# Attention and mixture-of-experts block: a fifth buffer for turned probability blocks, the output copy ahead of the short exponentials, and the stacking DMAs on ScalarE's queue

## The chip, the cores and the metric

The kernel runs on one core of a Trainium2 chip. The metric is the device time of one execution in microseconds (us). In the text PE is TensorE, DVE is VectorE, ACT is ScalarE, POOL is GpSimd, and SP is the engine that only issues DMAs and waits. A name with a q behind it (SPq, ACTq) in a row is that engine's instruction queue, where its DMA issues show.

## The reference, cut to what matters

```
xn  = layernorm(x)                                   # x: [2, 1024, 128]
q   = rope(xn @ wq.T)          per head              # 16 heads of 64
lat = xn @ w_kv_down.T                               # latent of 64
k   = rope(lat @ w_k_up.T);  v = lat @ w_v_up.T      # per head
p   = softmax(causal(q @ k.T / 8))                   # 1024 x 1024 per head and batch
att = concat_heads(p @ v) @ wo.T
ffn = sum_e combine[:, e] * (silu(xn @ up_e) @ down_e) + silu(xn @ s_up) @ s_down   # 16 experts, top 4
out = x + att + ffn
```

All of it is in float32. The kernel folds `w_v_up` and `wo` into one matrix per head (`mix`), so that the probabilities multiply the latent itself and one projection per head pair follows.

## The kernel before, in words

**Stages.** Up to 48 us the inputs are loaded, normalised and projected, and the routing weights are formed. From there to about 117 us the experts run. The rest is attention, and the change touches that alone.

**Steps.** Attention is a loop of 64 steps (`GRPS`). Step k treats two heads (one pair) and two blocks of 128 query rows each: a long one with 8, 7, 6 or 5 blocks of 128 keys (k mod 4 = 0, 1, 2, 3) and a short one with 1, 2, 3 or 4. So every step has nine key blocks per head. Four steps make a pair, two pairs make a unit of four heads, and eight units make the kernel (`UNITS`); a unit is eight steps.

**What one step passes through.** PE multiplies queries with keys (`scores`, L385), long rows first and short rows later. DVE adds the mask and takes row maxima (`row_max`, L771). ACT takes exponentials in place with their row sums (`softmax_exp`, L592). The nine blocks per head must then be turned, since the product with the latent contracts over keys. The first five blocks of the long rows are turned by DVE in 32 x 32 pieces (`turn_fast`, L784), and sixteen DMAs per two steps, issued by SP, put the pieces in place (`exchange`, L238). The other four are turned by PE (`turn_slow`, L409) into PSUM, and ACT copies them to SBUF (`copy_slow`, L495, tile `slowT`, two copies of 128 x 512 per step). PE then multiplies turned probabilities with the latent (`products`, L424), ACT copies the result to `oT` (`copy_output`), PE projects it (`project`, L435), ACT scales the projection by the reciprocal row sums (`scale_rows`, tile `scaled`), and POOL adds it to the accumulator (`add_head`, L854).

**Lag.** The products of a step come four loop turns after its exponentials (`LAG = 4`), and its projection one more. `slowT` has four buffers, and `copy_slow(k)` writes buffer k mod 4. It therefore waits for `products(k - 4)`, and these are the last thing that PE does in loop turn k.

**Orders, all written out by hand.** Every engine runs its instructions in order. PE in loop turn k: `long_scores(k+1)`, `project(k-5)`, `turn_slow(k)`, one rotary piece (`rotary`, L331 for queries, L333 and L334 for keys), `short_scores(k+1)`, `products(k-4)`. ACT in loop turn k: `scale_rows(k-5)`, the two long exponentials of step k+1, `copy_slow(k)` twice, the two short exponentials of step k+1, `copy_output(k-4)`. The rotary piece waits until the first half of `scale_rows(k-5)` has freed its PSUM bank, `turn_slow(k)` waits for all exponentials of step k, and `short_scores` waits for DVE's maxima of the long rows.

**Stacks.** The rotated queries and keys of a unit lie with 32 rows per head half. Before a pair of heads can be multiplied, four DMAs of 256 KB (`stack`, L226) put its rows into `qk`. There are two such groups of four per unit. For units 1 to 7 SP issues them between its exchanges: the first pair's in SP's loop turn 8n - 3, the second pair's in turn 8n - 1. PE needs them for `long_scores(8n)` and `long_scores(8n + 4)`. The eight stacks of unit 0 come before the loop. An exchange waits for the products that last read its destination, which end with an odd loop turn.

Of the kernel before, what the change touches and what calls it, by code (L numbers as in the profile page):

```python
# [7 lines left out]
f32 = mybir.dt.float32  # L8
# [6 lines left out]
P = 128  # L15
B, S, D = 2, 1024, 128
HEADS, HD, LAT = 16, 64, 64
# [3 lines left out]
UNITS = B * QUADS  # L21
HALF = HD // 2
# [8 lines left out]
LONG, SHORT = [7, 6, 5, 4], [0, 1, 2, 3]  # L31
RING = 8
LAG = 4
PAIRS = 2
GRPS = 4 * PAIRS * UNITS
FAST = 5
SLOW = 4


def unit_of(k):  # L40
    return k // 8
# [15 lines left out]
PIECES = 8  # L57
# [25 lines left out]
STACK = 16 * 4  # L83
# [3 lines left out]
def block_kernel(nc, x, wq, w_down, w_kup, w_vup, wo, gate, e_up, e_down, s_up, s_down,  # L87
                 c_rope, c_ident, c_mask, c_sel, c_lower, out):
    ctx = ExitStack()
    with ctx:  # L90
        def sb(name, shape, dt, into=ctx):
            return into.enter_context(nc.sbuf_tensor(name, shape, dt))
# [20 lines left out]
        qk = [sb(f"qk{p}", [P, 2, S], f32) for p in range(PAIRS)]  # L113
# [7 lines left out]
        roped = [roped0, sb("roped1", [P, 2, 2, S], f32)]  # L121
# [29 lines left out]
        prob_s = [[sb(f"prob_s{s}{a}", [P, TB], f32) for a in range(2)] for s in range(2)]  # L151
        zig = [sb(f"zig{s}", [P, 4, 2, 2, FAST, 32], f32) for s in range(2)]
        fastT = [sb(f"fastT{s}", [P, 4, 2, 2, FAST, 32], f32) for s in range(2)]
        slowT = [sb(f"slowT{s}", [P, 2, SLOW, P], f32) for s in range(4)]
        oT = [sb(f"oT{s}", [P, 2 * P], f32) for s in range(2)]
        scaled = [sb(f"scaled{s}", [P, 2, 2, P], f32) for s in range(2)]

        ps = ctx.enter_context(nc.psum_tensor("ps", [P, 8, TB], f32))
# [21 lines left out]
        def quad_rows(weights, t):  # L180
# [12 lines left out]
        long_done, short_done, max_done, exp_done, rden_done = map(  # L193
            sem, "long_done short_done max_done exp_done rden_done".split())
        slow_pe, slow_act, zig_done, pv_done, o_done, proj_pe, scaled_done, ad_done = map(
            sem, "slow_pe slow_act zig_done pv_done o_done proj_pe scaled_done ad_done".split())
        rope_pe, rope_dve, rot_done, stored = map(sem, "rope_pe rope_dve rot_done stored".split())
        in_fast = [sem("in_fast0"), sem("in_fast1")]
        in_qk = [sem("in_qk0"), sem("in_qk1")]
# [5 lines left out]
        @block.sync  # L205
        def _(sp):
            x_tiles = x.rearrange("b (i p) d -> p (b i) d", p=P)
            for half in range(2):
                tiles = slice(QB * half, QB * half + QB)
                sp.dma_start(acc[:, tiles, :], x_tiles[:, tiles, :]).then_inc(in_x[half], 16)  # L210
            sp.dma_start(wk_raw[:, :, 0, :], w_kup.rearrange("(c p) l -> p c l", p=P)).then_inc(in_wk, 16)
            sp.dma_start(lower[:], c_lower).then_inc(in_consts, 16)
            sp.dma_start(mask_raw[:], c_mask).then_inc(in_consts, 16)
            sp.dma_start(sel_raw[:], c_sel).then_inc(in_consts, 16)
            sp.dma_start(down[:, 0:ECH, :], e_down.rearrange("(c f) i h -> (f i) c h", f=2)).then_inc(in_exp, 16)
            sp.dma_start(down[:, ECH:, :], s_down.rearrange("(c p) h -> p c h", p=P)).then_inc(in_exp, 16)
            sp.dma_start(up[:, E * EI:], s_up).then_inc(in_exp, 16)
            sp.dma_start(up[:, 0:E * EI].rearrange("p (e i) -> p e i", i=EI),
                         e_up.rearrange("e h i -> h e i")).then_inc(in_exp, 16)
            sp.dma_start(rope[:], c_rope).then_inc(in_rope, 16)  # L220

            def stack(n, p):
                for a in range(2):
                    for t in range(2):
                        head, at = 2 * p + a, HD * a + HALF * t
                        sp.dma_start(qk[p][at:at + HALF, :, :],  # L226
                                     roped[n % 2][HALF * head:HALF * head + HALF, :, t, :]).then_inc(in_qk[p], 16)

            def exchange(j):

                s = j % 2
                sp.wait_ge(zig_done, 4 * j + 4)
                if j >= 2:
                    sp.wait_ge(pv_done, 2 * (j - 1))
                for turn_ in range(4):
                    for qi in range(4):
                        ki = (qi + turn_) % 4
                        sp.dma_start(fastT[s][32 * ki:32 * ki + 32, qi],  # L238
                                     zig[s][32 * qi:32 * qi + 32, ki]).then_inc(in_fast[s], 16)

            sp.wait_ge(rot_done, PIECES)
            for p in range(PAIRS):
                stack(0, p)

            out_tiles = out.rearrange("b (i p) d -> p (b i) d", p=P)
            for k in range(-1, GRPS):
                n = unit_of(k + 3)
                if (k + 3) % 8 == 0 and 1 <= n < UNITS:
                    sp.wait_ge(rot_done, PIECES * (n + 1))
                    stack(n, 0)  # L250
                n = unit_of(k + 1)
                if (k + 1) % 8 == 0 and 1 <= n < UNITS:
                    sp.wait_ge(short_done, 2 * 8 * n)
                    stack(n, 1)
                if k >= 0 and k % 2:
                    exchange(k // 2)
                if k == GRPS // 2 + LAG + 3:
                    sp.wait_ge(ad_done, GRPS)
                    sp.dma_start(out_tiles[:, 0:QB, :], acc[:, 0:QB, :]).then_inc(stored, 16)

            sp.wait_ge(ad_done, 2 * GRPS)
            sp.dma_start(out_tiles[:, QB:, :], acc[:, QB:, :]).then_inc(stored, 16)
            sp.wait_ge(stored, 32)


# [2 lines left out]
        def _(pe):  # L268
# [144 lines left out]
            def products(k):  # L413
                s, first = k // 2 % 2, QB * (unit_of(k) // QUADS)
                pe.wait_ge(slow_act, 2 * k + 2)
                pe.wait_ge(in_fast[s], SWAPS * (k // 4 + 1))
                if k:
                    pe.wait_ge(scaled_done, 4 * k)
                turned = [(0, kb, None) for kb in range(FAST)] + [(r, kb, n) for n, (r, kb) in enumerate(slow_blocks(k))]
                for at, (r, kb, n) in enumerate(turned):  # L420
                    for a in range(2):
                        to = ps[HD * a:HD * a + HD, 6, (r // 2) * P:(r // 2 + 1) * P]
                        probs = fastT[s][:, :, k % 2, a, kb, :] if n is None else slowT[k % 4][:, a, n, :]
                        last = nc.tensor.matmul(to, lat[:, first + kb, :], probs, start=(at == 0),  # L424
                                                stop=(at == len(turned) - 1))
                last.then_inc(pv_done, 1)

            def project(k):
                m0 = unit_of(k) % QUADS * 2 + pair_of(k)
                pe.wait_ge(o_done, k + 1)  # L430
                pe.wait_ge(rope_dve, min(k + LAG + 1 + LATER, PIECES * UNITS))
                for c in range(2):
# [8 lines left out]
            for w in range(PASSES):  # L441
                for k in range(PASS_CH + DOWN_LAG):
                    if k < PASS_CH:
                        c = k % ECH
# [17 lines left out]
                    if d >= 0:  # L462
                        c = d % ECH
# [8 lines left out]

            for k in range(-1, GRPS + LAG + 1):
                if 0 <= k and k + 1 < GRPS:
                    long_scores(k + 1)
                if k >= LAG + 1:
                    project(k - LAG - 1)
                if 0 <= k < GRPS:
                    turn_slow(k)
                for e in pieces_at(k):  # L480
                    if k >= LAG + 1:
                        pe.wait_ge(scaled_done, 4 * (k - LAG - 1) + 2)
# [10 lines left out]
        def _(act):  # L493
            def copy(dst, src, scale=1.0):
                return nc.scalar.activation(dst, src, ACT.Copy, scale=scale)  # L495
# [68 lines left out]
            for w in range(PASSES):  # L564
                for k in range(PASS_CH):
# [2 lines left out]
                        act.wait_ge(down_pe, w * PASS_CH + k - ECH + 1)  # L568
                    nc.scalar.activation(hid[:, k % ECH, :], ps[:, k % 2, :], ACT.Silu).then_inc(silu_act, 1)  # L569

            def copy_output(k):
                act.wait_ge(pv_done, k + 1)
                if k >= 2:
                    act.wait_ge(proj_pe, 2 * (k - 1))
                copy(oT[k % 2][:], ps[:, 6, 0:2 * P]).then_inc(o_done, 1)
# [18 lines left out]

            def copy_slow(k, a):
                act.wait_ge(slow_pe, 2 * k + a + 1)
                if k >= 4:
                    act.wait_ge(pv_done, k - 3)
                copy(slowT[k % 4][:, a], ps[:, 4 + a, :].rearrange("p (c n) -> p c n", c=SLOW)).then_inc(slow_act, 1)

            for k in range(-1, GRPS + LAG + 1):
                if k >= LAG + 1:
                    scale_rows(k - LAG - 1)
                if k + 1 < GRPS:
                    softmax_exp(k + 1, 0)
                    softmax_exp(k + 1, 1)
                if 0 <= k < GRPS:
                    copy_slow(k, 0)
                    copy_slow(k, 1)
                if k + 1 < GRPS:  # L610
                    softmax_exp(k + 1, 2)
                    softmax_exp(k + 1, 3)
                if LAG <= k < GRPS + LAG:
                    copy_output(k - LAG)

# [285 lines left out]
```

## Time and profile before

| | us |
|---|---|
| runs: median of 3 (lowest, highest) | 651.29 (650.45, 657.31) |
| the profiled execution, its own time | 647.46 |
| its span | 645.6 |
| PE busy in the span | 546.1 |
| DVE busy | 412.5 |
| ACT busy | 397.6 |
| POOL busy | 194.0 |

The profile is of one execution. Its span is the stretch from the first to the last instruction, and what lies around it makes up the rest of its own time. Busy time counts an engine's own instructions; waits, branches and DMA issues are not in it. The chain of waits follows the work that ended last back from the end: at each step to what released it. A releaser behind an arrow (`<-ACT oT L495`) is what ended an idle time of the engine that is named in front.

### The profile page before, as it was taken

Reading aid. Unit: us, or ns where it says so; the run is one execution under the profiler, and the core shown is the slowest. Engines: PE = TensorE matmul, PEld = TensorE weight load, DVE = VectorE, ACT = ScalarE, POOL = GpSimd, SP = SyncE. Lnnn points to the kernel's source line nnn. Section 1 sums busy time; section 2 is a strip of 40 time slices with the busy share of each in tenths; the row PEclk is TensorE's granted clock in tenths of the full one; section 3 lists DMA queues with packets and bytes.
Section 4 is the critical chain, followed back from the end, with each engine's and each line's share of the span. In section 5 each row is a group of like instructions: output and inputs, shape, how many; then the busy total and the mean of one; then the engine's idle time right before and its main releaser. Section 6 shows DMA issues by size and latency. Waiting matters only on the chain.

```text
span 645.6 us, 13816 instructions
## 1 busy us (share of the span) xinstructions
PE 546.1 (85%) x4907; PEld 390.7 (61%) x4914; DVE 412.5 (64%) x921; ACT 397.6 (62%) x1036; POOL 194.0 (30%) x271
## 2 busy tenths in 40 slices
PE   2999999777898989898988888898989898889764
PEld 2667676545566656666666666666666666556553
DVE  6677364587667767766667676767676776566400
ACT  2652222556676766766777677666776777878632
POOL 3035040022333333333343333333333332112212
PEclk9899999988999999999999999999999999999888
DMA  9200033034653564356336633664366336643331
GB/s 282 82 2 0 1 66 65 2 81 104 147 129 81 123 157 99 83 135 154 89 84 152 147 89 85 154 144 121 87 149 145 94 85 158 157 103 89 84 81 34
DMA packets 41620, 66.52 MB, mean 103 GB/s; under 512 B 13632, under 2 KB 20688, under 8 KB 41424
## 3 DMA queue, kind: packets, MB, share of 16 engines
q1 hardware_dynamic: 38992, 64.20, 42.0%
q10 hardware_dynamic: 2560, 1.45, 0.7%
q8 instruction: 39, 0.64, 0.4%
q14 instruction: 29, 0.24, 0.1%
HBM read 5.84 MB, written 1.05 MB: 11 GB/s over the span
## 4 chain that ended last, share of the span: by engine, by line
PE 68%; ACT 20%; issue 7%; DVE 3%; DMA 1%; ACTq 0%; POOLq 0%; SPq 0%; POOL 0%; DVEq 0%
PE ps L424 22%; PE ps L409 10%; ACT prob_s L592 10%; PE ps L385 9%; PE ps L435 7%; ACT slowT L495 6%; PE ps L331 4%; PE ps L450 4%; PE ps L468 4%; ACT oT L495 3%; PE ps L333 1%; PE ps L334 1%; DVE prob_l L771 1%; DMA acc<-x 1%; PE ps L347 1%
## 5 line engine op out<-in xcount | busy, mean ns | idle before, releaser
L771 DVE CUSTOM_DVE_ANT_0 prob_l<-ps,mask 128x1024 f32<-128x1024 f32 (+3 forms) x128 | 126.0, 1022 | 106.3 <-PE ps L385 106.3
L385 PE MATMUL ps<-qk 64*128 64x512 f32 (+3 forms) x768 | 159.6, 520 | 9.0 <-DVE negmax L771 8.5
L854 POOL TENSOR_TENSOR acc<-acc,scaled 128x256 f32<-128x256 f32 x128 | 93.4, 730 | 214.1 <-ACT scaled L495 209.1
L592 ACT ACTIVATE prob_l<-prob_l,negmax 128x1024 f32<-128x1024 f32 (+3 forms) x128 | 126.1, 999 | 13.2 <-DVE negmax L771 13.2
L495 ACT ACTIVATE slowT<-ps 128x512 f32<-128x512 f32 x128 | 69.4, 593 | 86.2 <-PE ps L424 86.2
L495 ACT ACTIVATE scaled<-ps,rden 128x128 f32<-128x128 f32 x256 | 73.1, 368 | 56.6 <-PE ps L435 56.6
L845 POOL TENSOR_TENSOR roped<-prod 128x256 f32<-128x256 f32 x64 | 46.5, 726 | 195.6 <-DVE prod L662 195.6
L385 PEld LDWEIGHTS ps<-qk 64*128 64x128 f32 x768 | 63.5, 186 | 65.9 <-issue 49.6
L435 PE MATMUL ps<-mix,oT 64*128 64x128 f32 x512 | 46.1, 299 | 64.6 <-ACT oT L495 64.6
L784 DVE STREAM_TRANSPOSE zig<-prob_l 128x640 f32<-128x640 f32 x128 | 100.2, 821 | 0.0
L435 PEld LDWEIGHTS ps<-mix,oT 64*128 64x128 f32 x512 | 33.7, 187 | 95.3 <-ACT oT L495 95.3
L424 PE MATMUL ps<-fastT,lat 128*64 128x128 f32 x1280 | 86.1, 282 | 5.6 <-ACT scaled L495 5.6
L424 PEld LDWEIGHTS ps<-fastT,lat 128*64 128x64 f32 x1280 | 70.5, 139 | 32.8 <-issue 31.1
L771 DVE CUSTOM_DVE_ANT_0 prob_s<-ps,mask 128x128 f32<-128x128 f32 (+3 forms) x128 | 57.1, 482 | 41.3 <-PE ps L385 41.3
L662 DVE TENSOR_TENSOR prod<-ps,rope 128x1024 f32<-128x1024 f32 x64 | 76.7, 1198 | 0.0
L592 ACT ACTIVATE prob_s<-prob_s,negmax 128x128 f32<-128x128 f32 (+3 forms) x128 | 70.5, 559 | 0.8 <-DVE negmax L771 0.8
L424 PE MATMUL ps<-slowT,lat 128*64 128x128 f32 x1024 | 68.5, 277 | 0.0
L424 PEld LDWEIGHTS ps<-slowT,lat 128*64 128x64 f32 x1024 | 59.9, 140 | 0.0
L409 PE MATMUL ps<-ident,prob_s 128*128 128x128 f32 x320 | 55.2, 283 | 0.0
L569 ACT ACTIVATE hid<-ps 128x512 f32<-128x512 f32 x32 | 19.1, 597 | 50.1 <-PE ps L452 39.1
L846 POOL TENSOR_TENSOR roped<-prod 128x256 f32<-128x256 f32 x64 | 46.5, 726 | 0.0
L791 DVE TENSOR_TENSOR hid<-hid,ps 128x512 f32<-128x512 f32 x32 | 22.0, 686 | 34.1 <-ACT hid L569 33.9
(121 smaller groups left out, 584.0 us busy)
## 6 DMA issues: line engine op xcount, KB each, us to landing
fastT<-zig SPq DMA_DIRECT2D x512, 80.0 KB, 2.1
qk<-roped SPq DMA_DIRECT2D x64, 256.0 KB, 4.3
acc<-x SPq DMA_DIRECT2D x2, 512.0 KB, 5.3
rope<-c_rope SPq DMA_DIRECT2D x1, 1024.0 KB, 11.1
out<-acc SPq DMA_DIRECT2D x2, 512.0 KB, 3.3
wq_raw<-wq ACTq DMA_DIRECT2D x1, 512.0 KB, 6.4
wo_raw<-wo ACTq DMA_DIRECT2D x1, 512.0 KB, 7.4
sel_raw<-c_sel SPq DMA_DIRECT2D x1, 512.0 KB, 7.1
```

The lines of the kernel that those rows point to most:

```text
L385: mm = nc.tensor.matmul(to, qk[p][half, 0, rows], qk[p][half, 1, lo:hi], start=True, stop=True)
L409: last = nc.tensor.transpose(ps[:, 4 + a, n * P:(n + 1) * P], row_sb(k, r + a)[:, kb * P:(kb + 1) * P], ident[:])
L424: last = nc.tensor.matmul(to, lat[:, first + kb, :], probs, start=(at == 0), stop=(at == len(turned) - 1))
L435: last = nc.tensor.matmul(ps[:, 7 - a, c * P:(c + 1) * P], oT[k % 2][half, c * P:(c + 1) * P], mix[half, m0, :], start=True, stop=True)
L495: return nc.scalar.activation(dst, src, ACT.Copy, scale=scale)
L592: nc.scalar.activation(row, row, ACT.Exp, bias=negmax[:, col:col + 1], scale=-1.0, accum_out=den[:, col:col + 1]).then_inc(exp_done, 1)
L662: nc.vector.tensor_tensor(prod[:, e % 2], halves_.unsqueeze(2).broadcast_to([P, 2, 2, QW]), rope[:, :, quarter(e)].unsqueeze(1).broadcast_ ...
L771: nc.vector.tensor_tensor_reduce(row_sb(k, r), row_ps(k, r), mask[:, S - width:], -1.0, 3e38, ALU.add, ALU.min, accum_out=negmax[:, col:co ...
L784: nc.vector.transpose(zig[k // 2 % 2][:, :, k % 2, a].rearrange("p c b n -> p b c n"), row_sb(k, a)[:, 0:FAST * P].rearrange("p (b c n) -> ...
L845: nc.gpsimd.tensor_tensor(to[:, 0, :], x1[:, 0, :], x2[:, 1, :], ALU.subtract)
L846: nc.gpsimd.tensor_tensor(to[:, 1, :], x2[:, 0, :], x1[:, 1, :], ALU.add).then_inc(rot_done, 1)
L854: nc.gpsimd.tensor_tensor(rows, rows, scaled[k % 2][:, a], ALU.add).then_inc(ad_done, 1)
```

## The change

Three edits. `slowT` gets `SLOTS = LAG + 1 = 5` buffers, and `copy_slow(k)` waits for `products(k - 5)` instead of `products(k - 4)`. In ACT's loop `copy_output(k-4)` moves from the end of the turn to a place ahead of the two short exponentials of step k+1. The stacks of units 1 to 7 leave SP's loop and go to ACT's: the first pair's group stands at the head of ACT's loop turn 8n - 2, the second pair's at the head of turn 8n, both ahead of `scale_rows`. Unit 0's stay on SP. At the end SP also waits for all stacks to have landed.

```diff
+SLOTS = LAG + 1
-        slowT = [sb(f"slowT{s}", [P, 2, SLOW, P], f32) for s in range(4)]
+        slowT = [sb(f"slowT{s}", [P, 2, SLOW, P], f32) for s in range(SLOTS)]
@@ SP
             for k in range(-1, GRPS):
-                n = unit_of(k + 3)
-                if (k + 3) % 8 == 0 and 1 <= n < UNITS:
-                    sp.wait_ge(rot_done, PIECES * (n + 1))
-                    stack(n, 0)
-                n = unit_of(k + 1)
-                if (k + 1) % 8 == 0 and 1 <= n < UNITS:
-                    sp.wait_ge(short_done, 2 * 8 * n)
-                    stack(n, 1)
                 if k >= 0 and k % 2:
                     exchange(k // 2)
...
+            for p in range(PAIRS):
+                sp.wait_ge(in_qk[p], STACK * UNITS)
             sp.wait_ge(stored, 32)
@@ PE, products
-                        probs = fastT[s][:, :, k % 2, a, kb, :] if n is None else slowT[k % 4][:, a, n, :]
+                        probs = fastT[s][:, :, k % 2, a, kb, :] if n is None else slowT[k % SLOTS][:, a, n, :]
@@ ACT
+            def stack(n, p):
+                for a in range(2):
+                    for t in range(2):
+                        head, at = 2 * p + a, HD * a + HALF * t
+                        act.dma_start(qk[p][at:at + HALF, :, :],
+                                      roped[n % 2][HALF * head:HALF * head + HALF, :, t, :]).then_inc(in_qk[p], 16)
...
             def copy_slow(k, a):
                 act.wait_ge(slow_pe, 2 * k + a + 1)
-                if k >= 4:
-                    act.wait_ge(pv_done, k - 3)
-                copy(slowT[k % 4][:, a], ...
+                if k >= SLOTS:
+                    act.wait_ge(pv_done, k - SLOTS + 1)
+                copy(slowT[k % SLOTS][:, a], ...
             for k in range(-1, GRPS + LAG + 1):
+                n = unit_of(k + 2)
+                if (k + 2) % 8 == 0 and 1 <= n < UNITS:
+                    act.wait_ge(rot_done, PIECES * (n + 1))
+                    stack(n, 0)
+                n = unit_of(k)
+                if 0 < k < GRPS and k % 8 == 0:
+                    act.wait_ge(short_done, 2 * 8 * n)
+                    stack(n, 1)
                 if k >= LAG + 1:
                     scale_rows(k - LAG - 1)
...
+                if LAG <= k < GRPS + LAG:
+                    copy_output(k - LAG)
                 if k + 1 < GRPS:
                     softmax_exp(k + 1, 2)
                     softmax_exp(k + 1, 3)
-                if LAG <= k < GRPS + LAG:
-                    copy_output(k - LAG)
```

## Rows read from the trace of the kernel before

**Rows 1.** Stretch: busy us of PE, PEld, DVE, ACT, POOL; granted clock, DMA share, GB/s.
```profile
160.00:290.00 130.00, 114.03 (x1134) 81.36 (x1134) 91.32 (x199) 90.06 (x245) 47.03 (x66) 1.00 0.52 120
```

**Rows 2.** Waits from 160 to 600 us: us in total, times, longest us.
```profile
ACT slowT L495 <- PE ps L424: 79.4, 57, 2.3
...
PE ps L435 <- ACT oT L495: 55.9, 56, 1.4
```

**Rows 3.** Chain of waits, 355 to 490 us: start us, us, what (sixteen steps apart).
```profile
359.48 2.14 PE ps L424 x36
...
485.75 2.14 PE ps L424 x36
```

**Rows 4.** Chain of waits, 382 to 416 us.
```profile
382.92 2.14 PE ps L424 x36
...
386.23 1.19 ACT prob_s L592 x4
...
387.74 0.71 PE ps L435 x8
388.46 1.02 PE ps L409 x8
...
389.99 1.06 PE ps L385 x4
...
394.35 1.40 ACT prob_s L592 x4
...
398.32 0.42 PE ps L385 x4
...
402.05 0.76 ACT prob_s L592 x4
...
412.36 0.90 PE ps L331 x4
```

**Rows 5.** Timeline, PE's long scores: start us, us, then [idle before <- releaser].
```profile
384.97 1.35 PE L385 MATMUL ps<-qk 64*128 64x512 f32 x8
...
393.09 1.99 PE L385 MATMUL ps<-qk 64*128 64x512 f32 x8
...
432.75 1.77 PE L385 MATMUL ps<-qk 64*128 64x512 f32 x8
```

**Rows 6.** Timeline of ACT and DVE, 385 to 396 us.
```profile
385.15 1.08 ACT L495 ACTIVATE slowT<-ps 128x512 f32<-128x512 f32 x2 [1.52 <-PE ps L424]
...
387.31 0.38 ACT L495 ACTIVATE oT<-ps 128x256 f32<-128x256 f32 x1
...
388.57 1.14 ACT L495 ACTIVATE scaled<-ps,rden 128x128 f32<-128x128 f32 x4 [0.88 <-PE ps L435]
...
395.11 1.23 DVE L771 CUSTOM_DVE_ANT_0 prob_l<-ps,mask 128x1024 f32<-128x1024 f32 x1 [1.52 <-PE ps L385]
```

**Rows 7.** Timeline of SP's DMA issues: one group of stacks, one exchange.
```profile
347.87 3.42 SPq L226 DMA_DIRECT2D qk<-roped  x4
...
432.91 10.65 SPq L238 DMA_DIRECT2D fastT<-zig  x16
```

**Rows 8.** All stacks (tile qk): ns min/median/max of an issue, then us to landing.
```profile
L226 SPq DMA_DIRECT2D qk<-roped x64: 586/633/2504, 90.3 to 554.0; - x64
...
DMA to landing us min/median/max: 3.1/4.3/6.2
```

**Rows 9.** Timeline of ACT's own DMA issues at the kernel's start.
```profile
1.23 1.26 ACTq L506 DMA_DIRECT2D wd_raw<-w_down  x2
...
4.33 0.46 ACTq L510 DMA_DIRECT2D wv_raw<-w_vup  x1
4.82 1.28 ACT L513 ACT_TABLE_LOAD   x1 [4.82 <-issue]
```

**Rows 10.** Timeline of SP's DMA issues at the kernel's start.
```profile
0.74 1.08 SPq L210 DMA_DIRECT2D acc<-x  x2
...
3.14 2.10 SPq L212 DMA_DIRECT2D lower<-c_lower  x1
```

More of the change, by code:

```diff
@@ L596, in copy_slow @@
                 act.wait_ge(slow_pe, 2 * k + a + 1)
-                if k >= 4:
-                    act.wait_ge(pv_done, k - 3)
-                copy(slowT[k % 4][:, a], ps[:, 4 + a, :].rearrange("p (c n) -> p c n", c=SLOW)).then_inc(slow_act, 1)
+                if k >= SLOTS:
+                    act.wait_ge(pv_done, k - SLOTS + 1)
+                copy(slowT[k % SLOTS][:, a], ps[:, 4 + a, :].rearrange("p (c n) -> p c n", c=SLOW)).then_inc(slow_act, 1)
             for k in range(-1, GRPS + LAG + 1):
+                n = unit_of(k + 2)
[6 more added lines that the diff above has]
+                    stack(n, 1)
                 if k >= LAG + 1:
```

## Prediction

> **What bounds the kernel now.** I read the busy times by stretch first. From 160 to 290 us PE is busy for 114.03 of 130 us, ACT for 90.06, DVE for 91.32, POOL for 47.03, and the granted clock is 1.00, which is the 2.4 GHz level [rows 1]. So PE is the fullest engine, there is no clock to gain, and the reader should see that 12% of PE's time is still free.
>
> The waits say where that time lies. From 160 to 600 us PE sits before the projection for 55.9 us in 56 waits, each ended by ACT's `oT` copy, and ACT sits before its `slowT` copies for 79.4 us, each ended by PE's products [rows 2]. Two engines wait for each other in a ring.
>
> The chain of waits gives the ring's length. Sixteen steps separate 359.48 and 485.75 us, so a step takes 126.27 / 16 = 7.89 us [rows 3]. One turn, in order of time [rows 4]: products 2.14 us to 385.06; the two `slowT` copies, after which the short exponentials start at 386.23, that is 1.17; the exponentials, 0.76, 1.19 or 1.40 by width (mean of first and last 1.08); 0.32 from their end at 387.42 until the projection starts at 387.74 (the `oT` copy); projection 0.71; turning 1.02; a rotary piece, 0.51 (389.48 to 389.99) for keys and 0.90 for queries, mean 0.70; short scores 0.42 to 1.06, mean 0.74. The sum is 2.14 + 1.17 + 1.08 + 0.32 + 0.71 + 1.02 + 0.70 + 0.74 = 7.88. The ring is the step, to a hundredth.
>
> PE's long scores are the one part of its work outside the ring: they run during ACT's stretch. They take 1.35 to 1.99 us [rows 5], mean 1.67, and start 0.09 before the products' end, so they add 1.58. PE's own work is then 2.14 + 1.58 + 0.71 + 1.02 + 0.70 + 0.74 = 6.89 us per step. That leaves 1.00 us of idle per step, which is the 55.9 us in 56 waits.
>
> **Fifth buffer and earlier output copy.** With five buffers the `slowT` copies of loop turn k wait for products that ended a whole turn before. They run right behind the long exponentials, during PE's products, and leave the ring. I set t = 0 at the products' end. ACT wakes after 0.09 (385.06 to 385.15), copies `oT` in 0.38, and PE sees it 0.05 later (387.69 to 387.74) [rows 4, 6]: 0.52. PE is busy with long scores until 1.26 (five blocks) to 1.90 (eight blocks), so the projection no longer waits.
>
> What is late next? Turning waits for the short exponentials, which now stand behind `oT`: 0.09 + 0.38 + 1.19 = 1.66 in the step where the long scores are shortest, against a projection that ends at 1.26 + 0.71 = 1.97. Covered, by 0.3. The rotary piece waits for half of `scaled`, some 0.65 of the 1.14 that start 0.12 after the projection [rows 6], against 1.02 of turning: covered. The short scores wait for two maxima of the long rows, 1.23 each at eight blocks [rows 6], 2.4 together, against 0.71 + 1.02 + 0.51 = 2.24 of PE work for keys: 0.2 uncovered in one step of eight. The last eleven turns have no rotary piece and lose 0.7 in the two or three with eight blocks. ACT's and DVE's own work, 90.06 and 91.32 of 130, is 5.5 us per step [rows 1], under 6.89.
>
> So 55.9 us go, less 8 x 0.2 = 1.6 and some 2 in the last steps: **-52 us** for both edits.
>
> **Stacks off SP.** SP loses 14 groups of four, 3.42 us each [rows 7], and this is worth nothing. The exchange starts 0.1 us after the products it waits for (432.91, PE's next long scores having started at 432.75) [rows 5, 7]; SP was not late. POOL's rotation waits for stacks two units back, which come at least five turns before.
>
> **Stacks onto ACT.** This is the cost. ACT runs in order, and at the kernel's start its first compute-side instruction begins at 4.82, as its last DMA issue ends (4.33 + 0.46) [rows 9], so an issue holds up what stands behind it. Behind each group stands `scale_rows`, behind that PE's rotary piece, behind that all of PE. Let g be the time of four issues. In turn 8n - 2 ACT reaches the group at 0.47 + 1.19 less the 0.11 by which successive ACT instructions overlap (387.31 against 387.42 [rows 4, 6]), that is 1.55. Half of `scaled` and its signal come at 1.55 + g + 0.70. PE would be ready at 1.26 + 0.71 + 1.02 = 2.99. The stall is g - 0.74. In turn 8n the exponentials are the narrowest (0.76) and the long scores have seven blocks (1.77 - 0.09): 1.12 + g + 0.70 against 3.41, a stall of g - 1.59. Per unit 2g - 2.33, for seven units.
>
> The trace has no stack on ACT, so g is bounded. Below: ACT's shortest own issue, 0.46 [rows 9], times four is 1.84. Above: three at SP's median of 0.633 and one at its maximum of 2.504 [rows 8] make 4.4. Nearest is the same group on SP, 3.42, in which the last issue is held until an earlier one has landed. I add 0.2: both groups reach ACT just as SP starts an exchange of 10.65 us [rows 7], and ACT's issues took 0.63 while SP issued too, against 0.46 for its last [rows 9]. So g = 3.6, the stalls are 2.86 and 2.01, and 7 x 4.87 = **+34 us**. (At g = 1.84 it is +9.5; at 4.4 it is +45.)
>
> Landing: in turn 8n - 2 the fourth issue starts at about 1.55 + 2.1 = 3.6 and lands 4.3 (median) to 6.2 (longest) later [rows 8], at 7.9 to 9.8. PE reaches `long_scores(8n)` at 2.99 + 2.86 + 0.90 + 1.06 + 2.14 = 9.95. It is covered, barely; each microsecond more would cost 7. The second group has three turns.
>
> **Sum.** 647.46 - 52 + 34 = 629.5 us for an execution like the profiled one, which lies 3.8 below the median of the runs: **633 us**.
>
> **Rivals.** *ACT's issues alternate with SP's (slower).* Each of four then waits for one of the exchange's as well: 4 x (0.63 + 10.65 / 16) = 5.2, with some 0.4 for the held last one 5.6. Stalls of 7 x (2 x 5.6 - 2.33) = 62 turn -52 into +10: 661 us. It decides against the change from g = 4.88, where the stalls reach 52. For it: the collision is built in, 14 times out of 14. Against it: at the kernel's start ACT issued two at 0.63 each from 1.23 us, while SP was issuing too and needed 2.10 for one of its own [rows 9, 10]; it was SP that waited. The Trainium skill speaks for it: "Perfetto Trace Analysis", section DMA Instruction — HWDGE (DVE, Sync), says that a descriptor generator shared by two sequencers is locked for one issue at a time. By that rule the sum would be nearer to 661; whether the rule acts between ACT and SP no run here shows yet. Chance 0.12.
>
> *ACT's issues are cheap.* With g = 1.84 the sum is -42.5, 609 us. For it: ACT's queue is empty and its issues at the start were as short as 0.46. Against it: those were other shapes, and the same group on SP, four issues that start behind each other, took 3.42. Chance 0.16.
>
> *A new wait takes the old one's place (the change doesn't do what it says).* The short exponentials now hang on the products as firmly as the projection did. If the 0.3 of cover is not there, or ACT ends its copies late in the steps with eight long blocks, 0.25 us per step comes back, 14 us in 56 steps: 647 us. For it: several covers are 0.2 to 0.4 wide. Against it: ACT has 5.5 us of work in a step of 6.9. Chance 0.15.
>
> **Numbers.** The forecast (g from 2.6 to 4.4: 619 to 645 with the median's 3.8) has 0.57. A measurement of this kernel can tell about 1% from no change, 6.5 us; this needs g below 4.4. Faster by over 1%: the forecast, the cheap case and a part of the third, 0.75. Within 1%: the rest of the third and the near side of the slower rival, 0.14. Slower: 0.11. The range runs from the lower bound of g (609) to just over the median before, 610 to 652; outside lie the far part of the slower rival and a little below.
>
> **What would show it.** The wait of the projection for `oT` should fall from 1.0 us to nearly nothing, that of the `slowT` copies for PE should vanish, and the step away from stacks should be 6.9 to 7.0 us. In its place there should be 14 waits of PE's rotary piece for `scaled`, 2 to 3 us each. Four stacks on ACTq should take 3.4 to 3.8 us; over 4.9 the forecast's sign is wrong. A wait of the long scores for `qk`, or a plain step of 7.3 or more, would break the other steps.

## The result and the profile after

The changed kernel takes 611.22 us (median of four runs, 605.46 to 616.5), the kernel before 653.54 beside it: a ratio of 0.932 (95% interval 0.921 to 0.943). The longest of the four runs fell into a slower state of the chip, and the ratio leaves it out. Run again beside the later experiments it came to 614.43, a ratio of 0.947 (0.940 to 0.953). The forecast was 633 us. The time lies inside the range, close to its lower end of 610, but the gain is more than twice the forecast: the profiled execution fell from 647.46 to 605.46, by 42.0 instead of 18.

The waits after, from 160 to 600 us, in the same columns as [rows 2]:

```profile
ACT oT L490 <- PE ps L419: 44.8, 61, 2.9
...
ACT scaled L490 <- issue: 34.3, 14, 2.6
...
PE ps L326 <- ACT scaled L490: 18.7, 12, 2.1
...
PE ps L380 <- DVE negmax L781: 9.5, 22, 1.0
...
PE ps L430 <- ACT oT L490: 2.9, 6, 0.5
PE ps L380 <- DMA qk<-roped: 1.9, 2, 1.4
```

The projection's wait for `oT` has gone from 55.9 to 2.9 us, and the `slowT` copies no longer wait for PE. In their place stand 14 times in which ACT was held by its own DMA issues, and 12 in which PE's rotary piece (L326) waited for `scaled`. The other two groups fall in the last unit, where no rotary piece is left; there the products wait for `scaled`, 1.40 and 0.25 us. These are the waits that the prediction named, but shorter than its 2 to 3 us: 2.0 to 2.1 in the turns 8n - 2 and 1.1 in the turns 8n. Two waits of the long scores (L380) for `qk` are new too: in the last two units PE had to wait 0.53 and 1.36 us for the first pair's stacks. The ring is open, and the stacks on ACT cost something.

How much each is worth is read from whole units. The starts of the products in the timeline after, two of them eight steps apart and the last that of step 59:

```profile
210.93 1.31 PE L419 MATMUL ps<-fastT,lat 128*64 128x128 f32 x20
...
268.57 1.31 PE L419 MATMUL ps<-fastT,lat 128*64 128x128 f32 x20
...
575.10 1.31 PE L419 MATMUL ps<-fastT,lat 128*64 128x128 f32 x20
```

A unit takes 57.64 us after, against 126.27 / 2 = 63.13 before [rows 3].

One group of stacks, in the timeline of the changed kernel (turn 8n - 2; the products end at 334.30 + 1.04 = 335.34):

```profile
334.30 1.04 PE L419 MATMUL ps<-slowT,lat 128*64 128x128 f32 x16
...
335.39 0.38 ACT L490 ACTIVATE oT<-ps 128x256 f32<-128x256 f32 x1 [0.88 <-PE ps L419]
335.40 0.61 ACTq L570 DMA_DIRECT2D qk<-roped  x1
335.43 9.68 SPq L239 DMA_DIRECT2D fastT<-zig  x11
...
335.67 0.61 ACT L594 ACTIVATE prob_s<-prob_s,negmax 128x384 f32<-128x384 f32 x1
336.04 0.82 ACTq L570 DMA_DIRECT2D qk<-roped  x1
...
336.26 0.60 ACT L594 ACTIVATE prob_s<-prob_s,negmax 128x384 f32<-128x384 f32 x1
...
336.89 2.46 ACTq L570 DMA_DIRECT2D qk<-roped  x2
...
339.48 1.14 ACT L490 ACTIVATE scaled<-ps,rden 128x128 f32<-128x128 f32 x4 [2.51 <-issue]
340.15 2.08 PE L326 MATMUL ps<-xT,wqT 128*128 128x256 f32 x4 [2.04 <-ACT scaled L490]
```

The reader is to see the row of the first issue (ACTq at 335.40). It begins with the `oT` copy, although both exponentials stand before it in ACT's program and start later, at 335.67 and 336.26. The four issues end at 339.35: g is 3.95 (the prediction had 3.6), but the group starts 0.06 us after the products' end and not 1.55.

### The profile page after: what moved, and what is told of

It is laid out like the page before. It is cut to its first block, busy times and chain, and to the rows that moved or that the text cites. A ratio compares the mean times of both kernels' runs of the same rounds, so it can differ in the third digit from the quotient of the medians.

```text
span 603.7 us, 13822 instructions
## 1 busy us (share of the span) xinstructions
PE 533.9 (88%) x4914; PEld 390.3 (65%) x4914; DVE 409.3 (68%) x921; ACT 397.5 (66%) x1036; POOL 194.0 (32%) x271
## 4 chain that ended last, share of the span: by engine, by line
PE 70%; DVE 8%; ACT 6%; ACTq 5%; issue 5%; DMA 3%; DVEq 0%; POOLq 0%; SPq 0%; POOL 0%
PE ps L419 22%; PE ps L380 21%; DVE prob_l L781 5%; ACTq L570 5%; PE ps L404 5%; PE ps L445 5%; PE ps L463 4%; PE ps L326 4%; PE ps L430 3%; DMA qk<-roped 2%; ACT scaled L490 2%; ACT prob_s L594 1%; ACT oT L490 1%; PE ps L447 1%; DMA acc<-x 1%
## 5 line engine op out<-in xcount | busy, mean ns | idle before, releaser
L380 PE MATMUL ps<-qk 64*128 64x512 f32 (+3 forms) x768 | 160.5, 523 | 21.0 <-DVE negmax L781 18.0
L380 PEld LDWEIGHTS ps<-qk 64*128 64x128 f32 x768 | 64.0, 187 | 80.3 <-issue 48.2
L419 PEld LDWEIGHTS ps<-fastT,lat 128*64 128x64 f32 x1280 | 68.8, 136 | 34.8 <-issue 32.0
L419 PE MATMUL ps<-fastT,lat 128*64 128x128 f32 x1280 | 84.0, 277 | 7.3 <-ACT scaled L490 7.2
L419 PE MATMUL ps<-slowT,lat 128*64 128x128 f32 x1024 | 67.0, 273 | 0.0
L419 PEld LDWEIGHTS ps<-slowT,lat 128*64 128x64 f32 x1024 | 58.3, 137 | 0.0
L490 ACT ACTIVATE oT<-ps 128x256 f32<-128x256 f32 x64 | 24.6, 384 | 45.8 <-PE ps L419 45.8
L326 PE MATMUL ps<-xT,wqT 128*128 128x256 f32 x128 | 35.4, 400 | 18.7 <-ACT scaled L490 18.7
L430 PEld LDWEIGHTS ps<-mix,oT 64*128 64x128 f32 x512 | 37.4, 187 | 15.1 <-issue 6.5
```

What stands on the lines that cost most here:

```text
L326: last = nc.tensor.matmul(to, wqT[:, w, :], xT[:, tokens], start=True, stop=True)
L380: mm = nc.tensor.matmul(to, qk[p][half, 0, rows], qk[p][half, 1, lo:hi], start=True, stop=True)
L430: last = nc.tensor.matmul(ps[:, 7 - a, c * P:(c + 1) * P], oT[k % 2][half, c * P:(c + 1) * P], mix[half, m0, :], start=True, stop=True)
```

## The experiments

All ratios are to the kernel before. This theory was formed from the rows above: ACT's queue issues a DMA while activations that stand before it are still waiting to run; what a group costs is the part that does not fit beneath them.

**Stacks back on SP.** The changed kernel with this undone:

```diff
             for k in range(-1, GRPS):          # SP
+                n = unit_of(k + 3)
+                if (k + 3) % 8 == 0 and 1 <= n < UNITS:
+                    sp.wait_ge(rot_done, PIECES * (n + 1))
+                    stack(n, 0)
+                n = unit_of(k + 1)
+                if (k + 1) % 8 == 0 and 1 <= n < UNITS:
+                    sp.wait_ge(short_done, 2 * 8 * n)
+                    stack(n, 1)
...
             for k in range(-1, GRPS + LAG + 1):  # ACT
-                ... both stack(n, ...) groups
```

> Fifth buffer and earlier output copy kept, the stacks back on SP's queue. Theory (the stacks on ACT only cost time: 14 stalls of PE's rotary piece, 2.3 and 1.2 us): the stalls vanish, every unit takes 53 to 55 us instead of 57.65, and the time is 18 to 25 us below the changed kernel, 60 to 66 us below the kernel before. Rival (the stacks had to leave SP): SP's issues per unit, four exchanges of 10.65 and two groups of 3.42, are 49.4 us and no longer fit well into a unit of 54; exchanges land late, PE waits for fastT, and the time is no better than that of the changed kernel.

Measured: 587.42 us, ratio 0.901 (0.894 to 0.907). Its products, first and last of the loop and one unit apart, and its busy time by stretch (columns as in [rows 1]):

```profile
158.73 1.31 PE L425 MATMUL ps<-fastT,lat 128*64 128x128 f32 x20
...
213.00 1.31 PE L425 MATMUL ps<-fastT,lat 128*64 128x128 f32 x20
...
267.04 1.31 PE L425 MATMUL ps<-fastT,lat 128*64 128x128 f32 x20
...
554.48 1.31 PE L425 MATMUL ps<-fastT,lat 128*64 128x128 f32 x20
```
```profile
160.00:290.00 130.00, 128.27 (x1312) 95.31 (x1310) 105.40 (x232) 105.30 (x287) 54.54 (x76) 1.00 0.58 136
```

A unit takes 54.04 us. PE is busy for 128.27 of 130 us. So SP was no bound, and the move of the stacks only cost time: 57.64 - 54.04 = 3.6 us per unit.

**Only the stacks moved.** The kernel before with the SP and ACT parts of the stacks' edit and nothing else.

> Kernel before with nothing but the stacks moved to ACT's queue. Prediction's account (ACT's issues start when the exponentials before them have run): PE's rotary piece stalls 14 times and the time rises by 25 to 30 us over the kernel before. New theory (ACT's queue issues a DMA while earlier activations still run, so a group starts within 0.3 us of the products' end): most of the group hides behind copies and exponentials, and the time rises by 3 to 10 us.

Measured: 664.12 us, ratio 1.021 (1.014 to 1.027), some 13 us slower. This lies between the two expectations: far below 25 to 30, a little above 3 to 10. The timeline of ACT decides on the mechanism:

```profile
298.65 0.60 ACT L489 ACTIVATE slowT<-ps 128x512 f32<-128x512 f32 x1 [1.91 <-PE ps L418]
298.96 0.62 ACTq L569 DMA_DIRECT2D qk<-roped  x1
299.14 0.59 ACT L489 ACTIVATE slowT<-ps 128x512 f32<-128x512 f32 x1
299.60 0.62 ACTq L569 DMA_DIRECT2D qk<-roped  x1
...
300.81 0.38 ACT L489 ACTIVATE oT<-ps 128x256 f32<-128x256 f32 x1
301.12 1.59 ACTq L569 DMA_DIRECT2D qk<-roped  x1
```

The first issue comes 0.31 us after the products release ACT, while a `slowT` copy, both exponentials with their two reads of the sums, and the `oT` copy are still to start. The group ends at 302.71, and the projection that `scaled` waits for runs from 301.24 to 301.95, so 0.8 us sticks out. The waits from 160 to 600 us:

```profile
PE ps L325 <- ACT scaled L489: 6.0, 12, 0.9
PE ps L379 <- DMA qk<-roped: 2.5, 3, 1.7
```

The stalls of the rotary piece sum to 6.0 us, and three waits of the long scores for late stacks, which the kernel before does not have, to 2.5. The rest of the 13 us was not taken apart.

**Issues held back until the exponentials have run.** The changed kernel with one more wait:

```diff
                     act.wait_ge(rot_done, PIECES * (n + 1))
+                    act.wait_ge(exp_done, 4 * k + 4)
                     stack(n, 0)
...
                     act.wait_ge(short_done, 2 * 8 * n)
+                    act.wait_ge(exp_done, 4 * k + 4)
                     stack(n, 1)
```

> The changed kernel, with one more wait ahead of each group of stacks on ACT: for the exponentials that stand before it. New theory (without that wait the issues run ahead of them): each group starts 1.0 to 1.5 us later than in the changed kernel, the stalls become 3.7 and 2.2 us, and the time is 13 to 20 us above the changed kernel. Prediction's account (the issues came after the exponentials anyway): the same time as the changed kernel, within 4 us.

Measured: 662.92 us, ratio 1.018 (1.011 to 1.025): 48 to 52 us above the changed kernel, where 13 to 20 were expected. The direction is the theory's, and the account with nothing to lose is out. The size is not, and the trace shows why:

```profile
299.73 3.38 ACTq L570 DMA_DIRECT2D qk<-roped  x4
...
303.92 2.08 PE L326 MATMUL ps<-xT,wqT 128*128 128x256 f32 x4 [3.12 <-ACT scaled L490]
...
305.92 2.08 PE L380 MATMUL ps<-qk 64*128 64x512 f32 x4
307.93 2.40 PE L419 MATMUL ps<-fastT,lat 128*64 128x128 f32 x20
...
310.12 1.09 PE L419 MATMUL ps<-slowT,lat 128*64 128x128 f32 x16
```
```profile
296.00:303.00 7.00, 4.79 (x60) 3.77 (x58) 5.26 (x13) 2.77 (x9) 1.41 (x2) 1.00 0.46 110
303.00:315.00 12.00, 11.08 (x71) 7.46 (x72) 4.35 (x9) 6.83 (x20) 3.40 (x5) 0.72 0.60 137
```

The stalls themselves grew as expected, from 18.7 us in 12 waits to 36.3 in 12, 1.5 us each. But after 3.12 us of idle PE runs at about half speed: the rotary piece takes 2.08 instead of 1.06, the short scores 2.08 instead of 1.13, the first products 2.40 instead of 1.31, and the granted clock of the stretch is 0.72, between 1.2 and 2.4 GHz. All twelve stalls of the rotary piece, 2.5 to 3.9 us long, were followed by one of 2.07 or 2.08. The 14 groups make the kernel 75.5 us longer than with the stacks on SP (662.92 - 587.42), 5.4 us each, of which the stalls are 3.0 (36.3 us, and 5.0 for the products of the last unit): a stall of 3 us costs about 2.4 more. In the changed kernel itself the six longer stalls lasted 2.01 to 2.11 us, and one of them, the one shown above, was followed by such a fall (2.08; the other five 1.13).

**Two issues per turn.** The changed kernel, with the first pair's group split over turns 8n - 3 and 8n - 2, the second pair's over 8n and 8n + 1 (`stack(n, p, a)` issues the two DMAs of one `a`):

```diff
-                    act.wait_ge(rot_done, PIECES * (n + 1))
-                    stack(n, 0)
+                    stack(n, 0, 1)
                 n = unit_of(k)
-                if 0 < k < GRPS and k % 8 == 0:
+                if 0 < k < GRPS and k % 8 < 2 and n > 0:
                     act.wait_ge(short_done, 2 * 8 * n)
-                    stack(n, 1)
+                    stack(n, 1, k % 8)
...
                     softmax_exp(k + 1, 1)
+                n = unit_of(k + 3)
+                if (k + 3) % 8 == 0 and 1 <= n < UNITS:
+                    act.wait_ge(rot_done, PIECES * (n + 1))
+                    stack(n, 0, 0)
                 if 0 <= k < GRPS:
                     copy_slow(k, 0)
```

> The changed kernel, with the stacks still on ACT but two per loop turn instead of four: the first pair's after the long exponentials of turn 8n - 3 and at the head of turn 8n - 2, the second pair's at the heads of turns 8n and 8n + 1. New theory (an issue on ACT costs only what does not fit under the activations already in its queue): two issues take 1.3 to 1.5 us and fit, the waits of the rotary piece for scaled fall from 12 to nearly none, units take 54 to 55 us and the time is that of e1_stacks_on_sp, within 6 us. Rival (each issue on ACT has a price of its own, 56 times some 0.4 us): half the loss or more stays, 12 us or more over e1_stacks_on_sp.

Measured: 586.58 us, ratio 0.905 (0.900 to 0.910), the same as with the stacks on SP. Its timeline of ACT:

```profile
342.54 0.38 ACT L490 ACTIVATE oT<-ps 128x256 f32<-128x256 f32 x1 [0.19 <-PE ps L419]
342.56 0.61 ACTq L569 DMA_DIRECT2D qk<-roped  x1
...
343.20 0.82 ACTq L569 DMA_DIRECT2D qk<-roped  x1
...
344.76 1.14 ACT L490 ACTIVATE scaled<-ps,rden 128x128 f32<-128x128 f32 x4 [1.07 <-PE ps L430]
```

The pair ends at 344.02, before the projection that `scaled` waits for. All 56 issues are still on ACT and they cost nothing that can be measured. So in this kernel, where ACT is not the fullest engine, an issue on ACT has no price of its own; only what sticks out does.

**The other edits alone.** Five buffers and nothing else:

> Kernel before with five slowT buffers and nothing else (output copy still behind the short exponentials, stacks on SP). Theory: the buffer alone opens the ring, since the short exponentials can then run before the products end; the time is within 4 us of e1_stacks_on_sp. Rival (the order of the output copy carries part of the gain): the oT copy still comes up to 0.5 us late in one step of four, 7 us or more over e1_stacks_on_sp.

Measured: 584.14 us, ratio 0.900 (0.895 to 0.906): the whole gain of the kernel with the stacks on SP.

The output copy moved ahead and nothing else (four buffers):

> Kernel before with nothing but the output copy moved ahead of the short exponentials; four slowT buffers, stacks on SP. Theory: the projection no longer waits for oT, but the slowT copies still wait for the products and the short exponentials behind them are late for PE's turning, by 0.2 to 0.5 us per step; the time falls by 30 to 45 us against the kernel before. Rival (the fifth buffer is needed for any gain): no change, within 8 us.

Measured: 611.07 us, ratio 0.942 (0.935 to 0.950), 40 us faster, of the 67 that the buffer alone gave. With four buffers the early copy lets the projection start, and what is late next is PE's turning, for the exponentials behind the `slowT` copies:

```profile
PE ps L409 <- ACT prob_s L592: 19.1, 44, 0.7
```

Five buffers and the stacks on ACT, without the early copy:

> The changed kernel without the earlier output copy: five buffers, stacks on ACT, oT copied behind the short exponentials. Theory (the copy's place adds nothing once there are five buffers; the stacks cost the same): the time of the changed kernel, within 6 us. Rival (the stacks on ACT need the early copy): 10 us or more above the changed kernel.

Measured: 616.32 us, ratio 0.949 (0.944 to 0.955), that of the changed kernel beside it:

> The changed kernel as it is, beside the others on one chip: 603 to 617 us, with the 14 waits of the rotary piece.

Measured: 614.43 us. With the fifth buffer the early copy gains nothing that can be measured. The timeline of the kernel with the buffer alone shows why:

```profile
384.61 1.04 PE L425 MATMUL ps<-slowT,lat 128*64 128x128 f32 x16
...
384.69 0.64 ACT L593 ACTIVATE prob_s<-prob_s,negmax 128x384 f32<-128x384 f32 x1
...
385.58 1.35 PE L386 MATMUL ps<-qk 64*128 64x512 f32 x8
...
385.88 0.40 ACT L496 ACTIVATE oT<-ps 128x256 f32<-128x256 f32 x1
```

The short exponentials start before the products end, and the `oT` copy behind them is done at 386.28, while PE is busy with long scores until 386.93. The ring needed one cut, the buffer, and the change made two.

## Why the prediction was right or wrong

**Right:** the ring as the bound; that both edits open it; that PE's own work sets the step after that; the 14 collisions of ACT's issues with `scale_rows`, their place and g (3.6 against 3.95 and, in turn 8n, 3.4); and that SP had no need to be relieved. The two ring edits were priced only together; the buffer alone is worth all of it. That the stacks' landing is covered held in five units of seven.

**Wrong in size**, by 24 us for one execution. That 611.22 still lies in the range is luck: its lower end of 610 was the case of cheap issues, with g = 1.84, and g was twice that. From the first products to those of step 59 the kernel before took 612.51 - 153.44 = 459.07 us (its timeline), the changed one 575.10 - 153.36 = 421.74, and the one with the stacks on SP 554.48 - 158.73 = 395.75. The rows of the first two that are not shown above, before and after:

```profile
153.44 1.31 PE L424 MATMUL ps<-fastT,lat 128*64 128x128 f32 x20
...
612.51 1.69 PE L424 MATMUL ps<-fastT,lat 128*64 128x128 f32 x20
```
```profile
153.36 1.31 PE L419 MATMUL ps<-fastT,lat 128*64 128x128 f32 x20
```

So:

| term | predicted | measured |
|---|---|---|
| both ring edits | -52 | -63.3 (395.75 - 459.07) |
| stacks on ACT | +34 | +26.0 (421.74 - 395.75) |
| steps 59 to 63 | 0 | -4.6 (19.08 - 23.70) |
| sum | -18 | -41.9 |

*One step that failed: "ACT reaches the group at 1.55" (8.0 of the 24 us).* The prediction took the order at the kernel's start, where nothing stood before the last DMA issue [rows 9], as proof that an issue waits for what precedes it. That row shows only that an issue holds up what follows. The first does not follow from the second: the group started about 1.5 us earlier in turn 8n - 2 and 1.0 in turn 8n. So the stalls were 2.0 and 1.1 us, not 2.86 and 2.01. Holding the issues back by about these amounts doubled the stalls, and cutting the groups so that they fit removed them. The clock's fall after one of the stalls and the two waits for late stacks, neither of which is in the prediction's sum, took a part of this back.

*Another step that failed, and the larger (11.3 us): PE's work of 6.89 us per step.* The projection was entered with 0.71 us, its time behind a wait [rows 4]. In the flow it takes 0.45. Long scores and projection in the chain of waits after the change:

```profile
367.61 1.28 PE ps L380 x8
368.89 0.45 PE ps L430 x8
```

Its weights are the `oT` that it waited for, so before the change their load (PEld) stood in the open, behind the wait; after it the load begins ahead of the projection's products. The first row is of the kernel before, the others of the changed one:

```profile
387.74 0.52 PEld L435 LDWEIGHTS ps<-mix,oT 64*128 64x128 f32 x8 [1.61 <-ACT oT L495]
```
```profile
309.39 0.53 PEld L430 LDWEIGHTS ps<-mix,oT 64*128 64x128 f32 x8
309.50 0.61 PE L430 MATMUL ps<-mix,oT 64*128 64x128 f32 x8
```

That is 0.26 us per step, some 15 us in 56. The whole loop agrees. PE's waits between the first products and those of step 59, in the kernel before and in the one with the stacks on SP:

```profile
PE ps L435 <- ACT oT L495: 61.2, 59, 2.9
```
```profile
PE ps L386 <- DVE negmax L772: 10.3, 23, 1.0
```

Without these waits the loop is 459.07 - 61.2 = 397.9 us before and 395.75 - 11.5 = 384.3 after (two single waits of 0.7 and 0.5 us besides the row): PE's own part fell by some 14 us, and the waits by 49.7, near the 52 of the forecast. The waits that are left come because PE now arrives sooner at the short scores: they wait for the maxima of the long rows in two of the four key steps, where one wait of 0.2 us per unit was foreseen. In the changed kernel's timeline:

```profile
319.20 0.49 PE L380 MATMUL ps<-qk 64*128 64x128 f32 x4 [0.49 <-DVE negmax L781]
...
325.70 0.70 PE L380 MATMUL ps<-qk 64*128 64x256 f32 x4 [0.23 <-DVE negmax L781]
```

*The third: the last steps.* The kernel before ran two of its last products at half speed, 3.87 and 3.71 us against 2.20, in a stretch with a granted clock of 0.86 (its chain of waits and its busy times after 612 us); the profiled execution of the changed kernel had 2.20 in all five. The kernel with the stacks on SP has three steps of 6.1 to 6.4 us there again, against 4.77, so this is not put down to the change.

**The rivals.** The alternation of the two queues did not come: it gave a g of 5.6, and g was 3.4 to 4.0. But something of it shows. In the window of the group above SP's five exchange issues had a median of 1.0 us, against 0.59 in the whole kernel, and ACT's stacks had a median of 0.81 against SP's 0.63 [rows 8]. The rule in the Trainium skill ("Perfetto Trace Analysis", DMA Instruction — HWDGE) that a shared generator is locked for one issue at a time agrees in kind with both sides slowing; at its full price, one issue for one, it does not. No run separates such a lock from other reasons for slower issues. Cheap issues were not the reason for the larger gain either: g was at its forecast. And no new wait took the old one's place: PE's turning waited for the short exponentials once, 0.7 us, and the short scores' waits for the maxima are 9.5 us against the 55.9 that went.

## What to carry to other kernels

A DMA issue at the head of an in-order engine's loop starts when the queue gets there, which here was up to six instructions before the engine did; ask whether it fits beneath the work already queued, and split a group that does not. Before adding up an engine's own work for a bound, take each duration from a place where that instruction did not wait: one behind a wait can contain a load that overlaps later. When a ring of two engines is the step, one cut can be enough, but not every cut is the same: here the buffer alone gave 67 us and the early copy alone 40. Test each edit alone before keeping all of them.

## What the runs showed of the hardware that was not expected

ACT's queue ran ahead of ACT: when the first issue began, six earlier instructions had not started and one was running (the rows of the kernel with only the stacks moved: a `slowT` copy, two exponentials, two reads of sums and the `oT` copy, behind a running `slowT` copy). The Trainium skill has the depth: "TensorE: Matmul & The Clock Gate", Engine queue depths (under Architectural detail), gives ScalarE a strict first-in-first-out queue of 8. The seven instructions of this row fit in it; no run here shows where the limit lies.

The fourth of four 256 KB stacks took longer on ACT as on SP: in the group shown the issues took 0.61, 0.82 and then 2.46 for two, and the longest single one 1.78. With two per turn the median fell to 0.614.

In the changed kernel an idle of about 2 us left PE's clock alone five times out of six; with the issues held back all twelve stalls of 2.5 to 3.9 us were followed by matmuls at half speed. In the stretch shown full speed came back some 6 us later (the second half of the products, at 310.12, took 1.09 again). So a stall's price is not its length: 1.5 us more for each of 14 cost some 50 us.
